# Zeroing a packed buffer by regions of positions, over more steps, with one wait per region

## The edit

The rows of `packed` are cut into five regions: region z holds places 100z to 100z + 99 of every expert. A region is written by four transfers of four experts each, 0.41 MB, and has a semaphore of its own. Two transfers are issued at the end of each of steps 1 to 10, region after region. The scatter of batch b waits for region b (batches from 4 on for region 4). The steps of GpSimd and ScalarE are written out up to step 10 for this, and their loop starts three steps later.

```diff
@@ -58,10 +58,11 @@
 ROWS = CAPACITY // RT
 DX = D + 2
 OUT_ROWS = 1 + TOKENS + CAPACITY
-ZERO_PARTS = 125
+ZERO_REGIONS = CAPACITY // TOK
+ZERO_PARTS, ZERO_EXPERTS = 50, 4
 EPS_LN = 1e-5
-ZERO_DMAS, ZERO_REPEATS = 8, 4
-ZERO_COLS = SLOTS // ZERO_PARTS * DX // (ZERO_DMAS * ZERO_REPEATS)
+ZERO_DMAS = ZERO_REGIONS * EXPERTS // ZERO_EXPERTS
+ZERO_COLS = TOK * DX // ZERO_PARTS
 NB = 3
 LAG = dict(project=1, values=2, valued=3, peak=3, peaked=4, attend=4, attended=5, output=5, route=6, gate=7)
 PEAK_BANKS = 3
@@ -208,7 +209,7 @@
         s_const = sem("constants")
         s_setup = sem("setup_steps")
         s_late = sem("late_constants")
-        s_zero = sem("zero_rows")
+        s_zero = sems("zero_rows_", ZERO_REGIONS)
         s_x_in, s_ctx_in = sems("x_in_", NB), sems("ctx_in_", NB)
         s_first = [sems(f"first_{half}_", NB) for half in "ab"]
         s_stack = [sems(f"stack_{half}_", NB) for half in "ab"]
@@ -480,8 +481,9 @@
                         pool.drain()
                         nc.gpsimd.tensor_copy(scatter_row[b][:], scatter_f[b][:])
                         pool.drain()
+                        reach = min(ZERO_REGIONS - 1, st.base - LAG["gate"])
                         for k in range(2):
-                            pool.wait_ge(s_zero, 16 * ZERO_DMAS)
+                            pool.wait_ge(s_zero[reach], 16 * EXPERTS // ZERO_EXPERTS)
                             nc.gpsimd.indirect_dma_start(
                                 packed, bass.IndirectOffsetOnAxis(ap=scatter_row[b][:, k:k + 1].bitcast(U32), axis=0),
                                 xn2[b][:, k, :], None).then_inc(s_scatter[b], 16)
@@ -518,7 +520,7 @@
                         pool.wait_ge(T["w1h"], 1)
                         nc.gpsimd.tensor_tensor(first_part(1), first_raw(0), first_part(0).bitcast(F32), ALU.subtract).then_inc(T["w1l"], 1)
 
-                pipeline(pool, step)
+                pipeline(pool, step, first=FIRST_FULL + NB)
 
             @block.scalar
             def _(act):
@@ -557,8 +559,8 @@
                         nc.scalar.activation(v_ones[st.buf(stage)][0:n, kt, :, 0:DH],
                                              src[0:n, 0:D].rearrange("p (h d) -> p h d", h=HEADS), ACT.Copy).then_inc(S[f"v{kt}"], 1)
 
-                empty = packed[0:SLOTS, :].rearrange("(p r) d -> p (r d)", p=ZERO_PARTS).rearrange("p (c r n) -> p c r n", c=ZERO_DMAS, r=ZERO_REPEATS)
-                ZERO_STEPS = 6
+                empty = packed[0:SLOTS, :].rearrange("(e z r) d -> z e (r d)", e=EXPERTS, z=ZERO_REGIONS)
+                ZERO_FIRST, ZERO_LAST = 1, 8 + NB
 
                 def step(st):
                     exp_chunk(st, 9, "attended")
@@ -608,11 +610,14 @@
                     exp_chunk(st, 8, "attend")
                     values(st, 1, turn[0], "values")
 
-                    if st.i is None and st.base < ZERO_STEPS:
-                        for c in range(st.base * ZERO_DMAS // ZERO_STEPS, (st.base + 1) * ZERO_DMAS // ZERO_STEPS):
-                            act.dma_start(empty[:, c], zeros[0:ZERO_PARTS, :].unsqueeze(1).to_broadcast([ZERO_PARTS, ZERO_REPEATS, ZERO_COLS])).then_inc(s_zero, 16)
-
-                pipeline(act, step)
+                    if st.i is None and ZERO_FIRST <= st.base < ZERO_LAST:
+                        n = st.base - ZERO_FIRST
+                        for c in range(n * ZERO_DMAS // (ZERO_LAST - ZERO_FIRST), (n + 1) * ZERO_DMAS // (ZERO_LAST - ZERO_FIRST)):
+                            e0 = c * ZERO_EXPERTS % EXPERTS
+                            block = empty[c * ZERO_EXPERTS // EXPERTS, e0:e0 + ZERO_EXPERTS].rearrange("e (p n) -> p e n", p=ZERO_PARTS)
+                            act.dma_start(block, zeros[0:ZERO_PARTS, :].unsqueeze(1).to_broadcast([ZERO_PARTS, ZERO_EXPERTS, ZERO_COLS])).then_inc(s_zero[c * ZERO_EXPERTS // EXPERTS], 16)
+
+                pipeline(act, step, first=FIRST_FULL + NB)
 
             @block.vector
             def _(dve):
```

## The program it belongs to

```python
capacity = ceil(1.25 * 3200 * 2 / 16)                       # 500
x = x + attention(layernorm(x), ctx_1024)                   # 16 heads, 361 keys
x2d = layernorm(x).reshape(3200, 256)
vals, idx = top_k(x2d @ router_w.T + router_b, 2)
pos = rank of each (token, choice) among its expert's       # cumsum of one-hot - 1
slot = where(pos < capacity, expert * capacity + pos, spill)
packed = zeros(16 * 500 + 1, 256).at[slot].set(rows of x2d)
h = gelu(packed @ w1 + b1)                                  # per expert
out = x + gate-weighted rows of (h @ w2 + b2) at slot
```

## Where the time went without the edit

| | |
|---|---|
| time, median of 3 runs | 1106.98 us (1106.44 to 1109.27) |
| the profiled execution | 1109.16 us, span 1107.4 us |
| TensorE matmul, VectorE, ScalarE, GpSimd busy | 86%, 60%, 54%, 50% |
| zero transfers (queue q10) | 4040 packets, 8.26 MB, 2.1% of 16 engines |
| 60 to 90 us | TensorE busy 10.79 us, granted clock 0.61 |
| 120 to 150 us | TensorE busy 24.35 us, granted clock 0.83 |
| 180 to 210 us | TensorE busy 28.36 us, granted clock 1.00 |
| first and last issue of zeros | 13.7 and 127.1 us |
| first and last scatter | 160.6 and 693.8 us |

### Profiler output for the unedited kernel

How to read it: one execution, slowest core, us unless ns; L and a number is a source line. 1 busy time by engine, 2 the same in 40 slices (tenths; PEclk the granted TensorE clock), 3 DMA queues, 4 the chain that set the end, 5 groups by cost and what they waited for, 6 DMA issues and landing times. The chain is left out here.

```text
span 1107.4 us, 24845 instructions
## 1 busy us (share of the span) xinstructions
PE 949.7 (86%) x8740; PEld 833.6 (75%) x8740; DVE 664.1 (60%) x1663; ACT 596.4 (54%) x1346; POOL 550.9 (50%) x641
## 2 busy tenths in 40 slices
PE   2535799999999999999997983499999999999993
PEld 1534688888878888887876772388988989899892
DVE  3223377777777777777774753066566565675651
ACT  1403466766767676676764651245555555555551
POOL 4622356666666666666663335303444334553345
PEclk9767889999999999999998985599999999999997
DMA  4465455656565565655654400425556545556433
GB/s 148 141 173 139 133 159 147 157 129 155 131 150 143 139 152 131 153 135 148 151 148 118 111 26 21 135 67 132 151 135 162 131 118 156 136 138 157 120 62 38
DMA packets 126286, 143.30 MB, mean 129 GB/s; under 512 B 45523, under 2 KB 103815, under 8 KB 126244
## 3 DMA queue, kind: packets, MB, share of 16 engines
q1 hardware_dynamic: 91036, 119.02, 40.0%
q0 software_dynamic: 31168, 15.48, 9.0%
q10 hardware_dynamic: 4040, 8.26, 2.1%
HBM read 60.24 MB, written 26.84 MB: 79 GB/s over the span
## 5 line engine op out<-in xcount | busy, mean ns | idle before, releaser
L649 DVE TENSOR_REDUCE neg_max<-peak_ps 100x1 f32<-100x362 f32 x512 | 262.4, 527 | 187.5 <-PE peak_ps L859 186.1
L536 ACT ACTIVATE probs<-score_ps 120x400 f32<-120x400 f32 (+1 forms) x384 | 194.0, 508 | 107.1 <-PE score_ps L839 103.2
L859 PE MATMUL peak_ps<-k_all,q_stack 96*100 96x362 f32 x512 | 187.8, 372 | 17.6 <-DMA k_all<-k_all 15.5
L839 PE MATMUL score_ps<-q_stack,k_all 128*120 128x200 f32 (+1 forms) x768 | 158.3, 289 | 34.3 <-DMA q_stack<-neg_max_t 33.1
L1242 ACT ACTIVATE hidden<-hid_ps,b_sb 128x500 f32<-128x500 f32 x128 | 86.6, 676 | 162.5 <-PE hid_ps L1181 145.0
L839 PEld LDWEIGHTS score_ps<-q_stack,k_all 128*120 128x120 f32 (+1 forms) x768 | 124.4, 189 | 57.9 <-issue 32.3
L1339 POOL DMA_INDIRECT out_x<-rows_out,token x64 | 144.0, 2249 | 29.0 <-issue 29.0
L1334 POOL TENSOR_TENSOR token_f<-spare,tags 125x4 f32<-125x4 f32 x16 | 10.5, 658 | 200.0 <-ACT rows_out L1232 195.6
L859 PEld LDWEIGHTS peak_ps<-k_all,q_stack 96*100 96x100 f32 x512 | 88.4, 174 | 25.1 <-DMA k_all<-k_all 16.3
L1301 DVE TENSOR_TENSOR hid_l<-hidden,hid_h 128x500 fp32r<-128x500 f32 x128 | 85.8, 671 | 34.3 <-ACT hid_h L1244 33.2
L1197 PE MATMUL out_ps<-k_all,hid_h 128*125 128x256 f32 x512 | 94.7, 283 | 3.0 <-DVE hid_l L1301 3.0
(11 more groups left out here) (145 smaller groups left out, 2155.0 us busy)
## 6 DMA issues: line engine op xcount, KB each, us to landing
x_all<-in_w SPq DMA_DIRECT2D x16, 1024.0 KB, 6.1
w_raw<-in_w SPq DMA_DIRECT2D x16, 1024.0 KB, 5.7
q_stack<-q_hl SPq DMA_DIRECT2D x256, 50.0 KB, 3.0
ctx_in<-in_ctx_t SPq DMA_DIRECT2D x32, 362.0 KB, 4.4
k_all<-k_h SPq DMA_DIRECT2D x128, 90.5 KB, 2.5
k_all<-k_l SPq DMA_DIRECT2D x128, 90.5 KB, 2.1
k_all<-k_all SPq DMA_DIRECT2D x64, 181.0 KB, 2.6
packed<-zeros ACTq DMA_DIRECT2D x8, 1007.8 KB
```

The costliest lines, as they stand in the source:

```text
L536: nc.scalar.activation(probs[u % RING][0:n, :], score_ps[u % 2][0:n, 0:4 * TOK], ACT.Exp).then_inc(S[f"exp{u}"], 1)
L649: nc.vector.tensor_reduce(neg_max[b][:, h:h + 1], peak_bank(b, h + (h > 1))[0:TOK, 0:KEYS_EVEN], AXIS_X, ALU.max, negate=True).then_inc(S[ ...
L839: last = mm(score_ps[u % 2][0:n, at:at + 2 * TOK], k_stack[b][:, p, t, k0:k0 + n], q_stack[b][:, p, t, :, :].rearrange("p e t -> p (e t)") ...
L859: mm(peak_bank(b, h + (h > 1))[0:TOK, 0:KEYS_EVEN], q_stack[b][0:PART_ROWS, p, t, e, :], k_stack[b][0:PART_ROWS, p, t, :], start=True, sto ...
```

## On the chip

Change in run time: +2.1%.

The changed kernel takes 1129.06 us (median of 4 runs, 1126.83 to 1131.37) where the kernel before took 1106.71 us beside it: a ratio of 1.0206, 95% interval 1.0168 to 1.0244. It is slower by some 22 us. The profiled execution of the changed kernel has a span of 1129.6 us, 22.2 us more than before.

What follows compares the result with a forecast made beforehand. It took transfers from SyncE's zero-slowed queue to bound the fill and TensorE to bound steps 6 to 10. 8 us gained, less 2 and 1 us, net 5 to 7 us: 1101 us, 8 in 10 between 1091 and 1110.

Steps and rivals of the forecast that it cites:

- the fill: First 145 us, filling the pipeline of batches: TensorE waits for transfers from SyncE's queue, slowed by zeros; 8 us gained.
- a difference of 16 us in slowed issues: SyncE's queue, steps 2 to 5: some 36 us of slowed issuing in the old order, some 20 us in the new.
- The halving: Half of the 16 us put on the path, as part falls where SyncE waits anyway: 8 us gained.
- That steps 6 to 10 lose at most 0.9 us each: TensorE-bound steps 6 to 10: SyncE's issues with zeros 18.6 us against 17.7 us; 2 us counted for all five.
- That the wait of batch 4's scatter costs 1 us: Batch 4's scatter may find its last two transfers, issued at the end of step 10, not yet landed: 1 us.
- The way to a slower kernel that the prediction named: Late stacks without slack: steps 6 to 10 lose about 3 us each, GpSimd in step 11 another 3; 1117 us, 0.16.

## Looking back

### Why the prediction was wrong

The main cause: at the end of each of steps 6 to 10 the change issues 0.83 MB of zeros about 2 us ahead of the shift row, the 6.2 KB transfer that the next scores need and that has next to no slack. With the same transfers issued in the same steps, but each pair near the start of its step and right behind a shift row, and nothing else changed, the kernel takes 1092.07 us and no longer 1129.06. Of this difference some 11 us are won before batch 3's shift row, in the fill, and the rest behind it.

**The five steps, added up.** The first line is from the kernel before, the second from the changed one: batch 3's shift row to batch 8's (length, busy us of PE, PEld, DVE, ACT and POOL, granted clock, DMA share, GB/s).

```profile
155.41:242.72 87.31, 83.72 (x981) 72.39 (x973) 66.55 (x205) 60.72 (x156) 56.92 (x79) 1.00 0.58 148
```

```profile
142.43:268.18 125.75, 103.71 (x986) 90.61 (x977) 67.63 (x206) 63.43 (x156) 56.92 (x80) 0.81 0.53 134
```

The loss is 38.4 us. Less the 13.0 us gained in the fill, 25.5 us are left at batch 8, and the whole run is 22.2 us longer. Of the loss TensorE's waits for the shift row make 19.5 us:

```profile
PE score_ps L844 <- DMA q_stack<-neg_max_t: 19.5, 5, 4.2
```

TensorE's busy time for almost the same number of matmuls (986 and 981 in the trace) makes 20.0 us (103.71 - 83.72), as the granted clock fell to 0.50 in or just behind each of the five waits and came back 7 to 10 us after it. The two add up to 39.5 us, 1.1 more than the loss. Half of the loss is thus work at the lower clock, which no row of waits shows.

**That the fill gets shorter: right, and undersized.** The prediction gave it 8 us, half of a difference of 16 us in slowed issues. The difference was well estimated: up to batch 3's shift row SyncE's 142 issues took 120.1 us before and 105.0 us after, 15.1 us less. The halving was what missed: that row came 13.0 us sooner, so most of the difference was on the path.

**That steps 6 to 10 lose at most 0.9 us each: the step that failed.** It compared SyncE's issuing, 13.6 us plus 5 us for the zeros, with a step of 17.7 us, and put the wait for any single transfer at nothing. The sum of issue times was not what failed: SyncE's 24 issues a step took 14.4 us before the change and 17.4 us with the zeros, where it had 18.6. What decides here is one small transfer's time from issue to landing. In an undisturbed step of before, the shift row was issued at 172.85 us, such rows land in 1.7 to 2.1 us, and the scores began at 175.00 without a wait: a slack of half a microsecond at most. The issue, the first scores that need it, and the time to landing of such rows, all before the change:

```profile
172.85 0.52 SPq L320 DMA_DIRECT2D q_stack<-neg_max_t  x1
```

```profile
175.00 0.46 PE L839 MATMUL score_ps<-q_stack,k_all 128*120 128x200 f32 x2
```

```profile
DMA to landing us min/median/max: 1.7/1.8/2.1
```

In the changed kernel the row took 5.9 to 7.0 us to land. Of that delay of some 5 us TensorE stood still for 3.9 us a step, and lost about as much again to the clock: 7.7 us where 0.9 was allowed. The mean DMA share could not show it, as it was lower in these steps than before, 0.53 against 0.58.

**Whether the volume itself was the cost: for the smaller part at most.** With each pair of zeros right behind a shift row, the five intervals that hold the zeros of steps 6 to 10 took 19.9 us each instead of 25.2, with the DMA engines busier, 0.64 of the time. With the zeros in the middle of the step they took 20.9 us. Against 17.5 us without zeros, 2.4 of the 7.7 us a step remain even at the best of the moments tried; how much of that the volume costs wherever it is put is not shown. With each transfer taken from 60 partitions and not 50, by their packets on 15 engines and not 10, the row landed in 5.1 us, not 6.8, and the kernel took 1113.3 us. The delay over 1.8 us fell from 5.0 to 3.3 us, by a third, as the bytes for each engine would. That fits a row that waits behind what lies queued on each engine; as the pieces were also smaller and no run shows single engines, it is not proof.

**That the wait of batch 4's scatter costs 1 us.** GpSimd waited for zeros once, 2.1 us. The step in which it did took 25.3 us, and the other four 24.3 to 25.7, so no cost of it can be seen.

**The way to a slower kernel that the prediction named** was the right kind, late stacks with no slack, priced at 3 us a step and 1117 us. It was 7.7 us a step, and the row concerned was the shift row. The clock's share was missing from the price. The chance given to a slower kernel, 0.16, was too low for a sum whose largest doubt was a slack that the trace of before could have given.

**What else was in the change.** With all zeros issued in steps 1 to 5, four transfers a step, steps 6 to 10 took 17.4 us each, as before the change (17.5). The waits by region and the longer written-out code cost those steps nothing. That kernel took 1119.22 us, since the fill was longer by 13.9 us; how much of that is the closer packing and how much the smaller transfers stays open.

### What to carry to other kernels

Before moving bulk traffic into a steady stage, look for the small transfer with the least slack in it, and set its issue to landing against the first instruction that needs it; the mean DMA share said nothing of that row here. Then choose the moment of issue by that row: behind it, not ahead of it, and not ahead of what stands before it in its queue. Price an idle gap of TensorE with the lower clock that follows it: here each microsecond of waiting cost about one more.

### What the runs showed of the hardware that was not expected

A transfer of 6.2 KB on SyncE's queue took 5.9 to 7.0 us, in place of 1.7 to 2.1, when 0.83 MB had been issued 2 us earlier on ScalarE's queue; a queue of its own did not keep it apart. The Trainium skill, "DMA: Bandwidth & Descriptors", section "Issuing engines are not separate DMA queues", says that DMAs started by different engines run on the same 16 DMA engines and interleave. The late landing behind another queue's zeros agrees with that.

Issuing took longer behind zeros, too: with the zeros in the middle of the step two issues of SyncE took 4.20 us, where such a pair took 1.15 us in an undisturbed step of before. On ScalarE, with four transfers of zeros in a row at the end of a step, issuing them took 4.72 to 6.30 us in steps 2 to 5, and behind the last two of these ScalarE's next exponentials began only after it had computed nothing for 4.44 and 4.72 us.

After an idle time of 3.47 us, TensorE's granted clock read 0.50, 1.2 GHz, for 8 us in which TensorE was busy without a gap, until it rose again.
